# Parameter load and three small GpSimd steps moved later in the opening of a cross-attention block

### What does this kernel compute?

```python
# x, ctx_2048: (16, 128, 256); first a small attention over channels, with residual
x = attention0(x, ctx)                       # 16-wide queries and keys
for layer in (1, 2):                         # then two cross-attention layers, 16 heads of 128
    h  = layer_norm(x) * scale + offset
    qh = (h @ wq + bq);  kh = (ctx @ wk + bk);  vh = (ctx @ wv + bv)
    kh = concat([kh, bias_k]);  vh = concat([vh, bias_v])      # one more key and value
    w  = softmax(qh @ kh.T / sqrt(128))
    x  = x + (w @ vh) @ wo + bo
h = layer_norm(x) * scale + offset
x = x + gelu(h @ w_fc1 + b_fc1) @ w_fc2 + b_fc2
```

### What was edited?

The parameter load moves behind the two halves of the first key weights and the second key piece in SyncE's list. On GpSimd, `bq` and the first five `key_column` steps move behind the lo parts of the first half and of key piece 1, ahead of `rows`. The steps themselves, and the lists of the other engines, are the same (the later lines of the GpSimd list are only wrapped anew).

```diff
--- before.py
+++ after.py
@@ -120,15 +120,16 @@
         1, xn 2 1, gelu 0 0 0, gelu 0 0 1, norm_out 2 1, gelu 0 1 0, gelu 0 1 1, gelu 1 0 0, gelu 1 0 1,
         gelu 1 1 0, gelu 1 1 1, y 0, y 1""",
     "gpsimd": """
-        bq, key_column 0, key_column 1, key_column 2, key_column 3, key_column 4, split_lo first 0, split_lo
-        k 1, rows, rstd 0 0, rstd 0 1, split_lo q 0, split_lo v 0, split_lo q 2, norm 0, split_lo q 3, norm
-        1, split_lo v 1, norm 2, split_lo k 4, key_column 5, split_lo v 2, norm 3, norm 4, residual_bias 0
-        0, split_lo q 4, norm 5, split_lo k 7, norm 6, split_lo v 5, key_column 6, residual_bias 0 1, norm
-        7, split_lo o 3, split_lo k 6, rstd 1 0, key_column 7, rstd 1 1, split_lo q 6, norm 8, split_lo q 7,
-        residual_bias 1 0, residual_bias 1 1, norm 9, norm 10, split_lo o 4, split_lo v 7, norm 11, norm 12,
-        norm 13, norm 14, norm 15, rstd 2 0, residual_bias 2 0, rstd 2 1, split_lo v 9, residual_bias 2 1""",
+        split_lo first 0, split_lo k 1, bq, key_column 0, key_column 1, key_column 2, key_column 3,
+        key_column 4, rows, rstd 0 0, rstd 0 1, split_lo q 0, split_lo v 0, split_lo q 2, norm 0, split_lo q
+        3, norm 1, split_lo v 1, norm 2, split_lo k 4, key_column 5, split_lo v 2, norm 3, norm 4,
+        residual_bias 0 0, split_lo q 4, norm 5, split_lo k 7, norm 6, split_lo v 5, key_column 6,
+        residual_bias 0 1, norm 7, split_lo o 3, split_lo k 6, rstd 1 0, key_column 7, rstd 1 1, split_lo q
+        6, norm 8, split_lo q 7, residual_bias 1 0, residual_bias 1 1, norm 9, norm 10, split_lo o 4,
+        split_lo v 7, norm 11, norm 12, norm 13, norm 14, norm 15, rstd 2 0, residual_bias 2 0, rstd 2 1,
+        split_lo v 9, residual_bias 2 1""",
     "sync": """
-        l0w, prm, first, load k 0, load k 1, rows, load k 2, load k 3, load q 0, load q 1, load v 0, load q
+        l0w, first, load k 0, load k 1, prm, rows, load k 2, load k 3, load q 0, load q 1, load v 0, load q
         2, store_rows, load q 3, load o 0, load v 1, load o 1, row 0, load k 4, load q 4, load v 2, row 1,
         bo, load v 3, load v 4, row 2, load o 2, row 3, load k 7, row 4, load k 5, load v 5, load o 3, load
         v 6, row 5, load q 5, row 6, load k 6, load q 6, load q 7, load o 5, load v 7, load o 7, row 7, load
```

### Where does the old version spend its time?

How to read it: one execution, slowest core, us unless ns; L and a number is a source line. 1 busy time by engine, 2 the same in 40 slices (tenths; PEclk the granted TensorE clock), 3 DMA queues, 4 the chain that set the end, 5 groups by cost and what they waited for, 6 DMA issues and landing times.

```text
span 155.8 us, 3270 instructions; the slowest of 8 cores (154.8 to 155.8 us)
## 1 busy us (share of the span) xinstructions
PE 151.6 (97%) x1176; PEld 144.8 (93%) x1176; DVE 107.5 (69%) x203; ACT 97.3 (62%) x250; POOL 74.9 (48%) x66
## 2 busy tenths in 40 slices
PE   7999999999999999999999999999999999999993
PEld 7778999999899998989999999999989999999992
DVE  0185779575566875899984693553788797757981
ACT  3289779366696788895274074369986793615430
POOL 1233844988559371729814310478992223301700
PEclk9999999999999999999999999999999999999999
DMA  5899979889368579978996034034000004400001
GB/s 124 198 333 316 319 146 284 284 271 284 113 165 229 152 107 269 254 203 208 322 222 170 0 139 137 0 137 135 6 0 0 0 4 90 179 4 2 0 0 67
DMA packets 8023, 22.87 MB, mean 147 GB/s; under 512 B 832, under 2 KB 2368, under 8 KB 7880
## 3 DMA queue, kind: packets, MB, share of 16 engines
q1 hardware_dynamic: 7464, 22.15, 50.3%
q10 hardware_dynamic: 544, 0.52, 1.3%
HBM read 22.15 MB, written 0.52 MB: 146 GB/s over the span
## 4 chain that ended last, share of the span: by engine, by line
PE 90%; DMA 5%; POOL 1%; ACT 1%; SPq 1%; issue 0%; DVE 0%
PE bank L438 28%; PE bank L591 14%; PE bank L426 14%; PE bank L557 9%; PE bank L581 9%; DMA raw<-w_all 5%; PE bank L618 5%; PE bank L568 4%; PE bank L626 4%; PE bank L532 1%; PE bank L539 1%; POOL wk_lo L301 1%; ACT wk_hi L655 0%; ACT qT L690 0%; PE bank L524 0%
## 5 line engine op out<-in xcount | busy, mean ns | idle before, releaser
L709 ACT ACTIVATE prob<-bank,nmax 128x129 f32<-128x129 f32 x64 | 22.7, 376 | 10.0 <-DVE nmax L837 8.5
L405 POOL TENSOR_TENSOR prob<-prob,rinv 128x512 f32<-128x512 f32 x16 | 17.8, 1118 | 22.8 <-DVE rinv L844 22.8
L301 POOL TENSOR_TENSOR wq_lo<-raw,wq_hi 128x1024 fp32r<-128x1024 f32 x6 | 14.3, 2385 | 11.5 <-ACT wq_hi L655 11.5
L301 POOL TENSOR_TENSOR wk_lo<-raw,wk_hi 128x1024 fp32r<-128x1024 f32 (+1 forms) x5 | 11.1, 2218 | 13.4 <-ACT wk_hi L655 13.4
L557 PE MATMUL bank<-kT,qT 128*128 128x129 f32 x128 | 16.9, 275 | 0.0
L581 PE MATMUL bank<-pT,v 128*128 128x128 f32 x128 | 16.9, 275 | 0.0
L301 POOL TENSOR_TENSOR wv_lo<-raw,wv_hi 128x1024 fp32r<-128x1024 f32 x6 | 14.3, 2386 | 4.4 <-ACT wv_hi L655 4.4
L837 DVE TENSOR_REDUCE nmax<-bank 128x2 f32<-128x258 f32 x32 | 12.8, 420 | 5.0 <-PE bank L557 4.7
L829 DVE SCALAR_TENSOR_TENSOR qT<-bank,bq_scaled 128x512 f32<-128x512 f32 x16 | 11.0, 686 | 7.5 <-PE bank L438 7.5
L581 PEld LDWEIGHTS bank<-pT,v 128*128 128x128 f32 x128 | 15.8, 191 | 0.2
L557 PEld LDWEIGHTS bank<-kT,qT 128*128 128x128 f32 x128 | 15.8, 191 | 0.2
(11 more groups left out here) (103 smaller groups left out, 382.4 us busy)
## 6 DMA issues: line engine op xcount, KB each, us to landing
raw<-w_all SPq DMA_DIRECT2D x33, 512.0 KB, 7.3
bv_less_bias_v<-bv_less_bias_v_rows SPq DMA_DIRECT2D x8, 256.0 KB, 7.0
v<-fc_in SPq DMA_DIRECT2D x1, 1024.0 KB, 5.0
raw<-w_all SPq DMA_DIRECT2D x2, 256.0 KB, 8.0
bo_rows<-bo_all SPq DMA_DIRECT2D x1, 384.0 KB, 6.9
cin<-ctx_in ACTq DMA_DIRECT2D x1, 256.0 KB, 3.6
x<-x_in ACTq DMA_DIRECT2D x1, 256.0 KB, 5.5
bv_less_bias_v_rows<-v SPq DMA_DIRECT2D x1, 256.0 KB
```

The costliest lines, as they stand in the source:

```text
L301: eng.tensor_tensor(w_lo, src, w_hi.bitcast(f32), ALU.subtract).then_inc(lo_count((kind, n))[0], 1)
L405: pool.tensor_tensor(prob[:, u % 2, :, 0:P], prob[:, u % 2, :, 0:P], rinv[:, u % 2, :].unsqueeze(2).to_broadcast([P, HG, P]), ALU.mult).th ...
L709: last = act.activation(prob[:, u % 2, h, :], score_ps[half][:, j * TS:(j + 1) * TS], ACT.Exp, bias=nmax[:, u % 2, half, j:j + 1], accum_o ...
```

### What were the times without the change?

| what | value |
|---|---|
| time, median of 3 runs | 157.26 us (157.23 to 157.72) |
| the profiled execution's own time | 157.56 us |
| its span, slowest core (all cores) | 155.8 us (154.8 to 155.8) |
| TensorE busy | 151.6 us, 97% |
| VectorE, ScalarE, GpSimd busy | 107.5, 97.3, 74.9 us |
| chain that ended last | PE 90%, DMA 5%, POOL 1%, ACT 1% |
| parameters: size, issue to landing | 74.0 KB, 4.2 us |
| scaling of the query biases on GpSimd | at 5.41 us, 0.29 us long |

### Did it help?

New time over old: 1.0103, so slower.

The change made the kernel slower: 159.26 us median of 5 runs (157.95 to 159.74) against 157.26 us, also of 5 (157.13 to 157.81). The ratio is 1.0103, with a 95% interval of 1.0075 to 1.0131. The profiled execution took 159.74 us, its slowest core 158.0 us. Both intervals lie above 1, so the kernel is slower; the size is less certain, and it is the kernel before whose time differs more between the two timings.

The account below looks back on a forecast made before the run. TensorE, busy for 97% of the span, was taken as the bound, so only an earlier start of its dense stretch could gain: 157.26 - 0.3 = 156.95 us, range 156.5 to 157.5 us.

Parts of the forecast that it names:

- the move on GpSimd: Between second lo part and rows: 0.84 us key columns, about 0.3 us query biases, against 0.60 us idle; no cost summed.
- GpSimd's later 1/std: Norm statistics: 1/std some 0.5 us later, perhaps under VectorE's long subtraction (1.47 instead of 0.57 us); transposes have about that slack.
- an earlier landing of the first key weights: Opening: first key half lands some 0.4 to 0.7 us earlier, with the 0.42 us parameter issue and 74 KB removed ahead.
- the forecast's premise: Opening: the chain begins with the first key half's load; ScalarE idled 0.46 us before rounding it.
- the 0.3 us term: Opening: of ScalarE's idle 0.46 us before rounding the first key half, 0.3 us counted as gained.
- The delayed store of the bias rows and the loads behind it: Bias rows' store and the load behind it go out about 1 us later, with several us to spare.
- The forecast's way to a slower kernel: Both 1/std stretched, TensorE waits about a microsecond for norm's transposes, loads behind store late: 157.9 us; slower by over 0.3%: 0.13.

Follow-up runs that it names:

- second timing: The change as it is, no edit, timed again beside the kernel before on another chip: 158.90 us against 158.04 us, ratio 1.0049.

### Why was the prediction wrong?

The forecast was 156.95 us, 0.3 us faster, with a range up to 157.5 us; 159.26 us was measured, 1.0103 times the time before (1.0075 to 1.0131), and 1.0049 times (1.0018 to 1.0081) in a second timing.

**The main cause is a collision that the forecast looked at from one side only.** The step that failed put the move on GpSimd at nothing in the sum: 1.1 us of small steps ahead of the bias rows and 1/std, against 0.60 us of idle time there and some slack before the norm's transposes. It said that GpSimd's later 1/std might be held under VectorE's long subtraction. In the change this did not happen: the first 1/std took 0.57 us on all eight cores and the second 1.47 us, as before. With the bias rows put ahead of the small steps it did happen, the two took 2.15 us together on six of eight cores, and the cores lost nothing (mean span 155.46 against 155.41 us). So the lateness of 1/std alone is harmless, as forecast. What the forecast missed is the other direction. The small steps push the 1.28 us bias-rows subtraction on GpSimd onto the norm's statistics, and there VectorE's addition of epsilon, 0.16 us before, lasts until GpSimd is done: 0.93 to 1.25 us on the eight cores. Everything behind it on VectorE moves, its subtraction for the third key piece among it, and TensorE's weight loads wait for that, 0.41 to 0.85 us on the eight cores.

The sum from the traces: the addition took 1.06 us in the mean of the cores, 0.90 us more than before. On the slowest core of before, TensorE reached the products that need that subtraction 0.33 us after it was done (20.45 - (18.90 + 1.22) us). That leaves 0.57 us; measured were 0.62 us between the small attention's first output product and the norm's first transpose (8.01 against 7.39 us, means of eight cores). With only the GpSimd list changed the mean core span rose by 0.54 us, to 155.95 us; with the whole change, timed beside the kernel before, by 0.51 us; and with the bias-rows step put ahead of the small ones inside the whole change it was 0.15 us below before. That identifies the cause of the half microsecond that every core loses.

The Trainium skill bears on this in "SBUF — State Buffer", section "SBUF: two separate sides": a VectorE operation with two SBUF inputs and a GpSimd operation that reads SBUF share one pair of ports, and whichever starts first "gets the pair for the whole instruction; the other fully blocks". The trace agrees: in the slowest core the addition, which reads two SBUF tiles, begins at 19.88 us inside GpSimd's subtraction, which reads SBUF from 19.52 to 20.81 us, and ends at 20.83 us.

**The gain was not there.** The forecast took 0.3 us from an earlier landing of the first key weights, up to the 0.46 us that ScalarE had idled ahead of them. In the change's profile they landed at 1.15 + 7.49 = 8.64 us in the mean of the cores, against 1.63 + 7.39 = 9.02 us. The forecast had counted on 0.4 to 0.7 us; it was 0.4 us in the change and nothing with the loads' order changed alone (9.05 us). And x, issued just behind them now and just ahead before, landed 5.90 us after its issue instead of 5.39 us (6.03 us with the loads' order changed alone). The small attention needs x, and its evacuations come ahead of the rounding on ScalarE. Before, the rounding of the first half was released by the weights' landing on seven of eight cores, in the change on none, and it began at 9.36 us in the mean against 9.05 us; in the profile of the second timing, which has no core as late as the two latest here, at 9.08 us. (In two other profiles with the old order of loads the weights released it on three and four cores, so the forecast's premise holds on some cores only.) With the loads' order changed alone, the mean core was 0.09 us shorter and the time ratio 1.0003 (0.9973 to 1.0033). The step that failed here treated x and context as fixed and only the weights as moved: the 0.3 us term measured nothing clear of the scatter.

**What is beyond the half microsecond.** The metric is the slowest of eight cores. In the first timing it lost 2.0 us (159.26 against 157.26 us; by the ratio 1.03%, 1.6 us), in the second 0.86 us. Most of the difference between the two timings lies in the kernel before, 157.26 us in the first and 158.04 us in the second; the change took 159.26 and 158.90 us. In the first profile of the change the slowest core got its context 5.06 us after the issue. TensorE stood idle for 0.67 us at 5.25 us, and its matmuls ran slowly until about 10.8 us: each of the two for the small attention's keys took 1.06 us, against 0.59 us on seven of the eight cores of before (0.62 and 1.04 us on its slowest), with a granted clock of 1.00 on record in both traces. The second slowest core, 157.0 us, got x 7.5 us after its issue, at most 6.3 us before. In the change with the bias rows put first, a core of 158.6 us got its first key weights 9.80 us after the issue; TensorE stood idle for 1.53 us, its granted clock fell to 0.50, and 16 products took 3.69 us instead of 2.10 us. With the old order of loads and the bias rows put first on GpSimd, a core of 157.4 us shows the same: weights after 8.39 us, a granted clock of 0.50, 3.53 us for the 16 products. So in these traces the long cores come from a late load, context, x or weights, and from what TensorE loses behind it.

How often this happens is counted, not explained. Spans over 1 us above their kernel's median were 17 of 136 with the change and 20 of 448 before; with the GpSimd list changed alone 4 of 88, with the loads' order changed alone 5 of 96. The collision does not seem to be the reason, as the change with the bias rows put first, which has none, still had 9 of 96. These counts are small, and whether the new order of the loads makes late landings more frequent stays open.

The delayed store of the bias rows and the loads behind it, which the forecast held harmless, do not appear in the chain of the kernel after. The forecast's way to a slower kernel (both 1/std stretched, the loads behind the store late) is therefore not what made it slower.

### What carries over to other kernels?

When an instruction is moved on GpSimd, lay its new interval over VectorE's list as well as the other way round: the engine with slack can hold the one without it. Here an addition of 0.16 us on the way to the norm lost 0.9 us. Put a long SBUF-to-SBUF step of GpSimd where VectorE works from PSUM or waits, and the small steps behind it: in the kernel before, the bias-rows subtraction (from 16.43 us, 1.28 us) lay over VectorE's addition of the attention's output from PSUM (at 17.00 us), which took its usual 0.48 us. Where a load is issued earlier, ask which other load it overtakes; a wait that ended with one landing may only pass to the next.

### What did the hardware show that I had not expected?

- A VectorE addition of 128x1 elements took up to 1.25 us, against 0.16 us, when it began under a GpSimd subtraction of 8x512 elements: a GpSimd instruction on eight partitions held a VectorE instruction on 128 until it was done. The one-input aggregation just ahead of it, begun under the same subtraction at 19.66 us, took its usual 0.18 us:

```profile
19.66 0.18 DVE L790 BATCH_NORM_AGGREGATE ln_mv<-ln_st 128x2 f32<-128x6 f32 x1
```

- With the first weight load issued 0.48 us earlier, x (256 KB, another queue) landed 5.72 to 6.03 us after its issue in the means of four profiles; with the old order in three profiles 5.28 to 5.67 us. With a 32 KB load ahead of the weights in place of the 74 KB parameters it was 4.75 us.
- A load that lands late costs more than its delay: on one core TensorE's idle 1.53 us was followed by a granted clock of 0.50, and 16 products took 1.6 us longer than on a core at 1.00 (3.69 against 2.10 us).
- Half a microsecond on every core showed clearly in the mean of the core spans (155.95 against 155.41 us), and was lost in the device time, the slowest of eight, whose interval was 0.9986 to 1.0058.
